# Mixed window blocks turned on TensorE, the softmax division on GpSimd, and full-row delta and C products in a two-layer window-attention and state-scan kernel

## The edit

In `attend`, the mixed rows no longer go through DRAM. ScalarE weighs the first neighbour into a tile `mix` (one window to a partition, 96 channels x 64 pixels), VectorE adds the other two, and TensorE transposes `mix` pixel by pixel (64 transposes a block, in 16 turns of four, through the PSUM tile of the queries); ScalarE copies each turn into `cx`, which now holds two blocks of 128 windows. The mixing falls in the units 6, 7, 0 and 1 of eight, the turns in the units 2 to 5. The gathers use a ring of four buffers. The softmax's multiply by the reciprocal moves from VectorE to GpSimd, which also issues the gathers. The matrix and bias of the queries are kept twice. `x` has two buffers in place of four. The weights of the window convolution leave SBUF before `attend`.

In `scan_pass`, the delta and C products contract over all 128 partitions, with weights that are zero in the other half's rows, where before they contracted over 33 partitions of their half; the B products keep their 33 rows.

```diff
@@ attend
-        cx = k.sb("d_cx", [C + 1, SLOTS, GW, P])
+        cx = k.sb("d_cx", [C + 1, 2, 128, P])
-        rows_near = k.sb("d_rows_near", [128, 2, TOPK, ROW])
+        mix = k.sb("d_mix", [128, C, P])
+        near_in = k.sb("d_near", [128, RING, ROW])
-        gcur = k.sb("d_gcur", [C, C + 1])
+        gcur = k.sb("d_gcur", [C, 2, C + 1])
...
-                def load_ctx(r, s):
-                    sp.dma_start(cx[0:C, s, :, :], cg[:, r, :, :]).then_inc(cx_in[s], 16)
...
+                def cross(t, e):
+
+                    if e == 0:
+                        pe.wait_ge(summed, t * (2 * QUARTERS) + (2 * QUARTERS + 4))
+                    wait(pe, kept, t * TURNS + (e - 1))
+                    for s in range(TS):
+                        mm = nc.tensor.transpose(p_t[0:C, e % 2 * 512 + s * 128:e % 2 * 512 + (s + 1) * 128],
+                                                 mix[:, :, e * TS + s], w["ident"][:])
+                    mm.then_inc(crossed, 1)
...
-                def step(n, k, i, live):
+                def step(n, k, i, side, live):
+                    more = list(turns(k, i))
                     if live(n + 2):
-                        make_queries(n + 2, k + 2, i)
+                        make_queries(n + 2, k + 2, i, side)
                     if live(n):
-                        make_values(n, k, 0)
+                        make_values(n, k, side, 0)
                     if live(n + 1):
-                        score(n + 1, k + 1, i)
+                        score(n + 1, k + 1, i, side)
+                    if more:
+                        if live(n + 2):
+                            pe.wait_ge(queries_out, n + 3)
+                        cross(i + 1, more[0])
+                        cross(i + 1, more[1])
                     if live(n):
-                        make_values(n, k, 1)
+                        make_values(n, k, side, 1)
                         turn(n, k)
+                    if more:
+                        cross(i + 1, more[2])
+                        cross(i + 1, more[3])
                     if live(n - 1):
                         apply(n - 1, k - 1)
...
-                    nc.scalar.dma_start(ctx_out[:, t, h, :], rows_near[:, h % 2, 0, :]).then_inc(ctx_done[h % 2], 16)
...
+                    nc.scalar.activation(quarter(h), near_in[:, piece(h, 0), :], ACT.Copy, scale=nbr_w[:, t, 0:1]
+                                         ).then_inc(weighed, 1)
+
+                def keep(t, e, side):
+
+                    act.wait_ge(crossed, t * TURNS + (e + 1))
+                    nc.scalar.copy(cx[0:C, side, :, e * TS:(e + 1) * TS],
+                                   p_t[0:C, e % 2 * 512:e % 2 * 512 + 512].rearrange("c (s w) -> c w s", s=TS)
+                                   ).then_inc(kept, 1)
...
+                    nc.vector.scalar_tensor_tensor(quarter(h), near_in[:, piece(h, j), :], nbr_w[:, t, j:j + 1],
+                                                   quarter(h), ALU.mult, ALU.add).then_inc(summed, 1)
...
-                        nc.vector.tensor_tensor(pn[:, s, :, :], ex[:, s, :, :],
...
+                    if t is not None:
+                        gather_ahead(t, h * TOPK + 5)
+                        gather_ahead(t, h * TOPK + 6)
+                    if live(m):
+                        pool.wait_ge(softmaxed, m * 2 + 2)
+                        nc.gpsimd.tensor_tensor(ex[:, s, :, :], ex[:, s, :, :],
                                                 rs[:, s, :].unsqueeze(2).to_broadcast([128, 8, P]),
                                                 ALU.mult).then_inc(p_ready, 1)
...
@@ scan_pass
-        wdt = k.sb(n_ + "wdt", [128, G, 128])
-        pick = k.sb(n_ + "pick", [128, 2, G, 128])
+        wdt = k.sb(n_ + "wdt", [128, G, 2, 128])
+        pick = k.sb(n_ + "pick", [128, 2, G, 2, 128])
...
-                def spread(to, lhs, s):
+                def spread(to, lhs, s, whole):
 
                     for h in range(2):
-                        mm = nc.tensor.matmul(to[:, h * MM:(h + 1) * MM], lhs[64 * h:64 * h + ROWS, :],
-                                              xd[64 * h:64 * h + ROWS, s % 2, :], start=True, stop=True)
+                        rows = slice(0, 128) if whole else slice(64 * h, 64 * h + ROWS)
+                        mm = nc.tensor.matmul(to[:, h * MM:(h + 1) * MM], lhs[rows, h, :], xd[rows, s % 2, :],
+                                              start=True, stop=True)
                     return mm
...
-                    spread(p_d[(s * G + g) % 2], wdt[:, g, :], s).then_inc(raw, 1)
+                    spread(p_d[(s * G + g) % 2], wdt[:, g, :, :], s, True).then_inc(raw, 1)
...
-                    spread(p_b, pick[:, 0, g, :], s).then_inc(b_made, 1)
+                    spread(p_b, pick[:, 0, g, :, :], s, False).then_inc(b_made, 1)
...
-                    spread(p_c, pick[:, 1, g, :], s).then_inc(c_made, 1)
+                    spread(p_c, pick[:, 1, g, :, :], s, True).then_inc(c_made, 1)
```

More of the change, by code:

```diff
@@ L561, in attend @@
     T = NW // 128
-    AHEAD = 2
     QUARTERS = 4
+    XSLOTS = 2
+    RING = 4
+    TURNS = 16
+    TS = P // TURNS
+    FIRST = 2
     ROW = C * P // QUARTERS
@@ L602, in attend @@
         biases = k.sb("d_biases", [C + 1, T])
-        gcur = k.sb("d_gcur", [C, C + 1])
-        gbcur = k.sb("d_gbcur", [C + 1, 1])
+        gcur = k.sb("d_gcur", [C, 2, C + 1])
+        gbcur = k.sb("d_gbcur", [C + 1, 2])
         folded, spread, cur_set = (k.sem("d_" + n) for n in ("folded", "spread", "cur_set"))
[L606 to L611, removed]
+        every_set, idx_set, weighed, summed, crossed, kept = (
+            k.sem("d_" + n) for n in ("every_set", "idx_set", "weighed", "summed", "crossed", "kept"))
+        got = [k.sem(f"d_got{s}") for s in range(RING)]
         def wait(eng, sem, value):
@@ L619, in over, with mixed, turns, within @@
             def over(eng):
[L620 to L626, removed]
-            return over
+                for j in range(-2, 2 * BODY):
+                    step(j, j % BODY, j // BODY, j // BODY % 2, lambda m: m >= 0)
+                with eng.Fori(1, T // 2 - 1) as ii:
+                    for odd in range(2):
+                        for k in range(BODY):
+                            i = ii * 2 + odd
+                            step(i * BODY + k, k, i, odd, lambda m: True)
+                for j in range(N - 2 * BODY, N + 3):
+                    step(j, j % BODY, j // BODY, j // BODY % 2, lambda m: m < N)
+            return over
+        def mixed(k, i):
+            if k in (6, 7):
+                return i + 2, k - 6
+            if k in (0, 1):
+                return i + 1, k + 2
+            return None, None
+        def turns(k, i):
+            if 0 <= k - FIRST < 4 and within(i + 1):
+                return range((k - FIRST) * 4, (k - FIRST) * 4 + 4)
+            return ()
+        def within(t):
+            return not isinstance(t, int) or 1 <= t < T
+        def turned_before(k, i):
+            count = (i + 1) * TURNS + 4 * min(max(k - FIRST, 0), 4)
+            return min(count, T * TURNS) if isinstance(count, int) else count
+        def piece(h, j):
+            return (h * TOPK + j) % RING
+        def piece_landed(t, h, j):
+            return t * (QUARTERS * TOPK // RING * 16) + ((h * TOPK + j) // RING * 16 + 16)
         def landed(i, k):
             return (i + k // BODY) * 16 + 16
+        def quarter(h):
+            span = C // QUARTERS
+            return mix[:, h * span:(h + 1) * span, :].rearrange("p c s -> p (c s)")
         def slot(k):
             return k % BODY // UPR
+        def windows(k, lo, hi, side):
+            return cx[:, (side + k // BODY) % 2, k % BODY * UW + lo:k % BODY * UW + hi, :]
         with nc.Block() as block:
@@ L673, in _ @@
                 for s in range(SLOTS):
+                    load_part(s, s)
+                    if s >= XSLOTS:
+                        sp.wait_ge(queries, (s - XSLOTS + 1) * UPR)
                     load_x(0, s, s)
[L675 to L678, removed]
                 per = T // B
@@ L725, in score @@
                                               tq[:, k % 2, v * P:(v + 1) * P],
-                                              cx[:, slot(k), (k % UPR) * UW + v, :], start=True, stop=True)
+                                              windows(k, v, v + 1, side)[:, 0, :], start=True, stop=True)
                     mm.then_inc(scores, 1)
@@ L765, in _ @@
                 pe.wait_ge(ones, 1)
+                for e in range(TURNS):
+                    cross(0, e)
                 units(step)(pe)
@@ new lines, in keep @@
+                def keep(t, e, side):
[3 more added lines that the diff above has]
+                                   ).then_inc(kept, 1)
+                for h in range(QUARTERS):
+                    weigh(0, h)
+                act.wait_ge(spread, 1)
+                for e in range(TURNS):
+                    keep(0, e, 0)
@@ L792, in _, with step @@
```

(82 more changed lines are left out.)

105 lines of the change are left out of this document (43 added, 62 removed).

## The computation

```
# layer 0, on x normalised by groups; N = 4096 windows of P = 64 pixels
sim_score, sim_index = top 3 windows of each window      # by max-pooled features
w = softmax(sim_score)
neighbors = xw[sim_index]                                # (N, 3, P, C)
context = einsum('nk,nkpc->npc', w, neighbors)           # the mixed windows
q = xw @ Wq + bq;  k = context @ Wk + bk;  v = context @ Wv + bv
attn = softmax(einsum('npc,nqc->npq', q, k) * scale)
out = (attn @ v + lepe) @ Wp + bp;  x = x + out
...
# layer 1, on x normalised again; K = 2 directions, R = 6, one state per channel
dts, Bs, Cs = split(x_proj(u))                           # 6 + 1 + 1 rows per image
delta = softplus(dt_proj(dts) + bias)
h[l] = exp(delta[l] * A) * h[l-1] + delta[l] * u[l] * Bs[l]
y[l] = h[l] * Cs[l] + D * u[l]
x = x + scale * out_proj(norm(y_forward + y_backward) * silu(z))
```

## Where the time went without the edit

| | |
|---|---|
| Time, median of 3 runs | 11698.29 us (11680.86 to 11723.83) |
| Profiled execution, its own time | 11710.07 us |
| Its span in the trace | 11708.4 us |
| Busy share of the span: TensorE, VectorE, ScalarE, GpSimd | 81%, 62%, 46%, 26% |
| DMA moved, mean rate | 2624.43 MB, 224 GB/s |
| `attend`: the products with the values run from / to | 2867 us / 5678 us |
| The scans (both passes) run from / to | 7738 us / 10237 us |
| GpSimd multiply, 128 x 1024 (in the scan), mean | 2.36 us |
| ScalarE copy out of PSUM, 97 x 1024 (queries), mean | 1.11 us |
| VectorE division of the softmax, 128 x 512, mean | 0.69 us |

### Its profile

How to read it: one execution, slowest core, us unless ns; L and a number is a source line. 1 busy time by engine, 2 the same in 40 slices (tenths; PEclk the granted TensorE clock), 3 DMA queues, 4 the chain that set the end, 5 groups by cost and what they waited for, 6 DMA issues and landing times. The chain is left out here.

```text
span 11708.4 us, 135012 instructions
## 1 busy us (share of the span) xinstructions
PE 9541.9 (81%) x41250; PEld 4864.4 (42%) x41250; DVE 7220.0 (62%) x7839; ACT 5438.1 (46%) x6922; POOL 3075.4 (26%) x1700
## 2 busy tenths in 40 slices
PE   7277888884777777777899899978888888899999
PEld 2024666653556555556433344422222222233333
DVE  9995343344666666666433322259998999855555
ACT  7234444452333333333333222258887666655555
POOL 0000000001112222221000000047776777744444
PEclk8687788787888888888999999976666666699999
DMA  6604665667999999999799766644445666699999
GB/s 170 173 7 122 179 181 163 172 188 214 287 278 279 278 279 278 274 278 274 223 335 331 263 204 202 206 138 161 161 161 183 245 245 245 214 281 272 272 275 277
DMA packets 1402203, 2624.43 MB, mean 224 GB/s; under 512 B 853362, under 2 KB 1053330, under 8 KB 1242386
## 3 DMA queue, kind: packets, MB, share of 16 engines
q1 hardware_dynamic: 918802, 2019.49, 57.6%
q0 software_dynamic: 69632, 402.69, 11.5%
q10 hardware_dynamic: 413696, 201.34, 6.1%
HBM read 1615.84 MB, written 1007.42 MB: 224 GB/s over the span
## 5 line engine op out<-in xcount | busy, mean ns | idle before, releaser
L1477 POOL TENSOR_TENSOR s_db<-s_dl,s_ui 128x1024 f32<-128x1024 f32 x384 | 906.1, 2360 | 2245.3 <-DVE s_dl L1515 2245.3
L745 PE MATMUL d_p_o<-d_at,d_vt 128*96 128x128 f32 x4096 | 697.8, 342 | 737.7 <-DVE d_pr L879 714.4
L1471 POOL TENSOR_TENSOR s_acc<-s_yt,s_acc 128x1024 f32<-128x1024 f32 x384 | 905.9, 2359 | 685.2 <-DVE s_yt L1510 348.5
L1194 PE MATMUL v_pc<-v_xi,v_band 128*128 128x512 f32 x2304 | 993.1, 594 | 46.8 <-DMA v_xi<-mid_xc 46.8
L745 PEld LDWEIGHTS d_p_o<-d_at,d_vt 128*96 128x96 f32 x4096 | 637.3, 215 | 790.9 <-issue 770.4
L1504 DVE TENSOR_TENSOR_SCAN s_hs<-s_da,s_hs,s_p_b 128x1024 f32<-128x1024 f32 x384 | 901.1, 2347 | 39.8
L1365 PE MATMUL s_p_b<-s_xd,s_pick 33*128 33x512 f32 x1536 | 587.3, 851 | 299.2 <-DVE s_hs L1504 299.2
L800 ACT ACTIVATE d_tq<-d_p_t,d_gbcur 97x1024 f32<-97x1024 f32 x256 | 285.1, 1114 | 1167.9 <-PE d_p_t L702 1167.9
L1685 POOL TENSOR_TENSOR o_gt<-o_tn,o_zi 96x1024 f32<-96x1024 f32 x256 | 602.3, 2353 | 854.9 <-DVE o_tn L1668 854.9
L1194 PEld LDWEIGHTS v_pc<-v_xi,v_band 128*128 128x128 f32 x2304 | 437.3, 190 | 602.7 <-issue 602.7
L1046 DVE TENSOR_SCALAR p_xo<-p_px,p_bcur 96x1024 f32<-96x1024 f32 x256 | 327.6, 1280 | 580.8 <-PE p_pz L1016 567.9
(11 more groups left out here) (172 smaller groups left out, 19344.2 us busy)
## 6 DMA issues: line engine op xcount, KB each, us to landing
s_ui<-mid_u SPq DMA_DIRECT2D x384, 512.0 KB, 4.3
a_x<-in_x SPq DMA_DIRECT2D x128, 768.0 KB, 5.2
l_xr<-in_x SPq DMA_DIRECT2D x128, 768.0 KB, 7.4
mid_xg<-l_xn ACTq DMA_DIRECT2D x128, 768.0 KB, 7.3
mid_part<-l_xr POOLq DMA_DIRECT2D x128, 768.0 KB, 7.0
d_xw<-in_x SPq DMA_DIRECT2D x128, 768.0 KB, 15.5
d_pr<-mid_part SPq DMA_DIRECT2D x128, 768.0 KB, 11.2
mid_ctx<-d_rows_near ACTq DMA_DIRECT2D x128, 768.0 KB, 10.0
```

The lines of the kernel that those rows point to most:

```text
L745: mm = nc.tensor.matmul(p_o[:, 2 * j:2 * j + 2, :, :].rearrange("c n r k -> c (n r k)"), vt[:, k % 2, j, :], at[:, k % 2, 2 * j:2 * j + 2, ...
L1194: mm = nc.tensor.matmul(pc[j % 2 * GROUPS + g][:], band[:, j % 2, dx, :], xi[:, j % SLOTS, t, b:b + 2, dx:dx + W], start=(dx == 0), stop=( ...
L1471: nc.gpsimd.tensor_tensor(to, yt[:, g, :], to, ALU.add).then_inc(added, 1)
L1477: nc.gpsimd.tensor_tensor(db[:, m, :], dl[:, m, :], ui[:, ss, gg, :], ALU.mult).then_inc(gained, 1)
```

## On the chip

Change in run time: -4.7%.

The changed kernel takes 11146.91 us (median of 4 runs, 11123.34 to 11157.48), against 11692.83 us for the kernel before beside it: the ratio is 0.9526, with a 95% interval from 0.9502 to 0.9551. The forecast was faster by 308 us; it is faster by 546 us, and the time stands at the low edge of the stated range (11140 to 11620 us).

What follows compares the result with a forecast made beforehand. The prediction took DMA to bound the attention stage and, in the scans, VectorE to wait for TensorE's B product. 11698 us less 220 (attention) and 90 (scans) gave about 11390 us, 8 in 10 between 11140 and 11620.

Steps and rivals of the forecast that it cites:

- The DMA engines bound the stage before: Attention stage, 4000 to 4600 us: DMA full (share 1.02, 278 GB/s), TensorE busy 73%, so DMA bounds it.
- A unit with transposes takes 10.7 us: Attention stage, four units of eight: TensorE gains 1.2 us of transposes a unit; estimated at 10.7 us.
- 8.9 us a unit from a count of records: Attention stage's end, without mixing or context traffic: a unit takes about 8.9 us at clock 1.00.
- A unit with mixes takes 10.2 us: Attention stage, the other four units, with mixes and gathers: estimated at 10.2 us, 10.45 averaged over both kinds.
- The base: Attention stage before the change: a unit of 16 windows takes 11.3 us, from which 0.85 us is saved.
- GpSimd's multiply lengthens the softmax chain: Attention stage, units with mixes: GpSimd's multiply, about 1.2 us, lengthens the softmax chain.
- The scan clock comes near 1, and a quarter of a microsecond a group returns: Scan passes: near clock 1 TensorE needs some 5.5 us a group, under VectorE's 6.0; 90 us over 384 groups.
- strongest doubt: Scans: clock stays 0.68, serial products cost 1.6 us more a group, 600 us, about 12080; overall slower chance 0.13.

## Afterwards

### Why the prediction was wrong in size

The direction and both places of the gain came out as forecast: the attention stage and the scans. The forecast was 308 us in all, and 546 us were measured.

**Main cause.** Of 560 us between the two profiled executions, 396 come from the attention stage and 172 from the scans. In the scans it is the full rows of the delta and C products: with those two products alone put back to 33 rows, the kernel took 177 us more, 175 of them in the scans. Their gain is the granted clock, 1.00 in place of a mean of 0.68, which shortens the B product that VectorE waits for. In the attention stage it is the mixed rows that no longer go through DRAM, in two ways. Over the 256 units (2804 us before, 2444 us after), taking the store's landing out of the old kernel's gather loop, with all traffic kept, gave 124 us. Putting stand-in traffic of the same number of bytes beside the changed kernel took 173 us back. What lies between these two kernels (2680 and 2617 us), 63 us, is the rest of the new arrangement, not split further. The start-up of the stage gave some 36 us more, with one block mixed ahead and not two. The order in which such parts are taken matters, the stand-in traffic ran in part from DRAM to DRAM and in part in 2-KB pieces, and single executions differ by some 16 us in this stage: so the shares are not exact.

**"The DMA engines bound the stage before": half of it.** They were full (share 1.02, 279 GB/s). But VectorE also waited 306 us in 1200 for gathered rows, and the gathers waited for the landing of an earlier store, with two buffers for gather, mix and store. With buffers of their own for the mixed rows that wait fell to 0.5 us, the same engines carried 293 GB/s, and the unit went from 11.0 to 10.5 us. A share of 1.02 thus did not mean that no more could be carried.

**"A unit with transposes takes 10.7 us": this step failed, and it is the largest miss.** The forecast took the tail of the stage before, read as 8.9 us a unit from a count of records, for TensorE's own time, and put the transposes on top. The 10.7 us is not the sum of its terms: with sixteen transposes at the 0.15 us that it had for one, 8.9 us becomes 11.3. And TensorE was busy only 33.87 of 40 us in the stretch that gave the 8.9. The time line of that tail shows 8.40 us a unit with 1.23 us of TensorE idle, waiting for VectorE to empty the single PSUM tile of the output. Half of the sixteen transposes of such a unit are issued in that gap: a unit with them takes 8.72 us, all of it TensorE at clock 1.00 (8.75 us on the average of the blocks). By the starts of the groups the transposes take 1.85 us; with 1.23 us of idle time gone, 0.3 us came off the other products. Against the estimate this is 2.0 us x 128 units, some 250 us.

**"A unit with mixes takes 10.2 us": near.** The average of all units is 9.58 us, so these average 2 x 9.58 - 8.72 = 10.4 us. They are uneven: in one block 8.8 us, 16.2 us and 10.5 us, the long one with the DMA engines full at 335 to 353 GB/s while TensorE waits and its mean clock falls to 0.58. The base was also taken too high: 11.3 us is the middle of the stage, and the average over it 11.0 us, which hid some 75 us of the miss.

**"GpSimd's multiply lengthens the softmax chain": no effect to be seen.** With the multiply back on VectorE the ratio to before is 0.9525, with it on GpSimd 0.9526.

**"The scan clock comes near 1, and a quarter of a microsecond a group returns": the mechanism held, the term was sized at half.** The granted clock went from a mean of 0.68, a mixture of the two levels (1.2 and 2.4 GHz), to 1.00. Before the change one B product took 2.08 us in a stretch at 0.53 and the next 1.13 us at 1.00; after it, 1.13 us. TensorE's time per chunk-group was forecast at 5.5 us and is 5.65 us, as long as before. But it is shared out otherwise: delta and C, made early enough, became longer (C from 1.6 to 1.95 us), while the B and x products, of unchanged shape, went from 1.52 to 1.12 us and from 1.58 to 0.93 us a group. VectorE's wait for B was 0.45 us a group and is now 0.0; from the first to the last output the two scans are 173 us shorter, 0.45 us for each of the 384 groups. The forecast had compared the sum of TensorE's work with VectorE's and kept half of the wait; what counted was the length of the product that stood on the path.

Before the change TensorE was busy 87% of the forward scan at clock 0.68; in the tail of the attention stage, with 96 to 128 rows in all products, it was busy 85% at clock 1.00. With C and delta over 128 rows the scan has clock 1.00, and with them over 33 rows in the same kernel 0.68. The Trainium skill, "TensorE: Matmul & The Clock Gate", Part 1, says that the chip sets the clock ratio by how busy the engine has been. Read as the profile's busy share, that would have given the two stretches before the same clock, and full rows nothing to gain; here the runs show 177 us between 33 and 128 rows, and the measurement decides. The same page of the Trainium skill, Part 3 on packing small matmuls, says that products in different row groups run at the same time in the array. The trace agrees: at clock 1.00 the four C records of 33 rows, two in each half of the rows, took 1.02 us together, and the four over full rows take 1.98 us. The forecast's strongest doubt, 600 us lost by giving this up, would have needed the clock to stay low.

### What to carry to other kernels

Before work is added to an engine, read its time line in the stretch where nothing else holds it: idle time ahead of a product takes in new work for nothing, and the unit's length is not the engine's work. Where transfers seem to fill the DMA engines, look also for a loop of few buffers that has a store's landing in it; the two hide behind each other, and each gave less alone than the whole. Where one engine waits for another, size the piece on the path, not the sum of the other's work.

### What was not expected of the hardware

Full-height products made other products of the same kernel faster: B and x records, unchanged, went from a mean of 846 and 953 ns to 641 and 601 ns. And a copy of about 100 MB from DRAM to DRAM in pieces of 6 KB beside the attention stage cost 378 us, at a DMA share of 0.73, where the same copy in 256-byte pieces cost 56 us at 0.94. The stores that shared its queue landed in 24.6 us instead of 7.7. Where the 6-KB copy ran alone the DMA share was 0.25, four of 16 engines, so a mean share well under 1 can hide engines that are full.
